# Spreading the projections of an attention unit over the unit before it, and writing the first stack rows with ScalarE

## What was changed

In each unit the projections now stand at fractions 0, 0.05, 0.12 and 0.2 of the unit's score work. A new step `split` (high part, low part, placement) stands apart from `proj`, at 0.08, 0.13, 0.22 and 0.32. The score pieces of the first half stand from 0.28 to 0.48, those of the second half from 0.50 to 0.91. For the first unit, six of the sixteen `value` steps are mixed with the projections. The first 32 partitions of every stack are written by ScalarE, four activations of 32 x 512 per projection, from `rc`; the second copy of the high part stays with SyncE (4 DMAs), and the low rows are placed by 4 DMAs that GpSimd issues. In phase A the steps are put in another order on all engines, and the DMAs that clear DRAM and load `out_w` are issued once the gathers are done.

```diff
 # phase A, TensorE
-                for n in range(0, 4):
-                    embed(n)
+                embeds(0)
                 combine(0)
                 turn("r", 1)
+                combine(1)
+                embeds(1)
                 turn("s", 0)
...
 # phase A, SyncE
                 const["load"](sp)
+                for g in range(GT):
+                    sp.wait_ge(gathered[g], QT * 16)
+                const["clear"](sp)
...
         def prepare():
-            out = [(1.6, ("proj", p)) for p in range(PROJ)]
-            for p, (qt, h, s) in enumerate(pieces):
-                out.append((0.1 + min(QB, (qt + 1) * P - s) * 1.05e-3, ("score", p)))
-            return out + [(0.3, ("combine", 0)), (1.5, ("maxima", 0))]
+            out = [(t, ("proj", p)) for p, t in enumerate((0.0, 0.05, 0.12, 0.2))]
+            out += [(t, ("split", p)) for p, t in enumerate((0.08, 0.13, 0.22, 0.32))]
+            for k, (start, end) in enumerate(((0.28, 0.48), (0.50, 0.91))):
+                own = [p for p, (qt, _, _) in enumerate(pieces) if qt // SPB == k]
+                cost = [0.25 + min(QB, (pieces[p][0] + 1) * P - pieces[p][2]) / QB for p in own]
+                for i, p in enumerate(own):
+                    out.append((start + (end - start) * sum(cost[:i]) / sum(cost), ("score", p)))
+            out += [(0.92, ("combine", 0)), (0.925, ("maxima", 0))]
+            return sorted(out, key=lambda step: step[0])
...
         def units(step):
+            value = iter(range(TILES))
+            first = [("proj", 0), ("proj", 1), ("value", next(value)), ("split", 0), ("value", next(value)),
+                     ("proj", 2), ("split", 1), ("value", next(value)), ("proj", 3), ("value", next(value)),
+                     ("split", 2), ("value", next(value)), ("value", next(value)), ("split", 3)]
...
 # SyncE
-                    send(hi, 0)
-                    send(hi, 1 if j == 0 else 2)
-                    sp.wait_ge(lo_ok, n * PROJ + p + 1)
-                    send(lo, 2 if j == 0 else 1)
+                    row = 1 if j == 0 else 2
+                    for h in range(HPG):
+                        sp.dma_start(dst[row * DK:(row + 1) * DK, b, h, at].bitcast(F32),
+                                     hi[h * DK:(h + 1) * DK, j, :].bitcast(F32)).then_inc(stacked[j][k][b], 16)
...
 # GpSimd, behind the low part
+                        pool.wait_ge(lo_ok, n * PROJ + p + 1)
+                        for h in range(HPG):
+                            pool.dma_start((q3t, k3t)[j][row * DK:(row + 1) * DK, b, h, k * QB:(k + 1) * QB].bitcast(F32),
+                                           lo[h * DK:(h + 1) * DK, j, :].bitcast(F32)).then_inc(low_in[j][k][b], 16)
...
 # ScalarE
                         act.activation(hi[:, j, :], rc[:, j, :], ACT.Copy).then_inc(hi_ok, 1)
+                        at = slice(p // 2 * QB, (p // 2 + 1) * QB)
+                        for h in range(HPG):
+                            act.activation((q3t, k3t)[j][0:DK, b, h, at], rc[h * DK:(h + 1) * DK, j, :], ACT.Copy
+                                           ).then_inc(top_ok, 1)
...
 # TensorE, before the first score piece of a half
                             pe.wait_ge(stacked[j][qt // SPB][b], STACK * (n // 2 + 1))
+                            pe.wait_ge(low_in[j][qt // SPB][b], LOWS * (n // 2 + 1))
+                        pe.wait_ge(top_ok, (n * PROJ + 2 * (qt // SPB) + 2) * HPG)
```

More of the change, by code:

```diff
@@ L165, in _, with root_of @@
                     gather(n)
-                for g in range(GT):
+                def root_of(g):
                     at = slice(g * QT, (g + 1) * QT)
@@ L172, in _ @@
                     pool.tensor_tensor(rstd[:, at], var[:, at], nhalf[:, :], ALU.pow).then_inc(rstd_ok, 1)
+                for g in range(GT - 1):
+                    root_of(g)
                 for r in range(2):
@@ L181, in _ @@
                                              ).then_inc(wr_ok, 1)
+                root_of(GT - 1)
                 pool.wait_ge(wr_ok, 8)
@@ L241, in _, with embeds @@
                 turn("r", 0)
-                for n in range(0, 4):
-                    embed(n)
+                def embeds(g):
+                    for n in range(g * QT, (g + 1) * QT):
+                        embed(n)
+                embeds(0)
                 combine(0)
                 turn("r", 1)
+                combine(1)
+                embeds(1)
                 turn("s", 0)
-                for n in range(4, 8):
-                    embed(n)
-                combine(1)
                 turn("r", 2)
+                combine(2)
+                embeds(2)
                 turn("s", 1)
[L252 to L258, removed]
                 combine(3)
                 bias()
+                turn("r", 3)
+                embeds(3)
+                turn("s", 2)
                 turn("s", 3)
@@ L291, in _, with group @@
                 act.activation(wch[0:EMB + 1, 0, :], wc[0:EMB + 1, :], ACT.Copy).then_inc(wch_ok, 1)
+                def group(g):
+                    for n in range(g * QT, (g + 1) * QT):
+                        squares(n)
                 high("w", 0)
+                weight(0)
                 high("r", 0)
-                weight(0)
-                for n in range(0, 4):
-                    squares(n)
+                group(0)
+                weight(1)
+                high("r", 1)
                 act.wait_ge(b_in, 16)
                 act.activation(brh, brow, ACT.Copy).then_inc(brh_ok, 1)
-                high("r", 1)
-                weight(1)
+                group(1)
+                weight(2)
                 high("s", 0)
-                for n in range(4, 8):
-                    squares(n)
                 high("r", 2)
-                weight(2)
+                weight(3)
+                group(2)
                 high("s", 1)
[L307 to L313, removed]
                 for j in range(3):
@@ L316, in _ @@
                     act.activation(wq[:, 0, j * D:(j + 1) * D], pw[j][0:EMBX, :], ACT.Copy).then_inc(wqh_ok, 1)
+                high("r", 3)
+                group(3)
+                high("s", 2)
                 high("s", 3)
@@ L363, in _ @@
                 low("w", 0)
+                weight(0)
                 low("r", 0)
-                weight(0)
+                weight(1)
+                low("r", 1)
                 dve.wait_ge(brh_ok, 1)
                 dve.tensor_tensor(brl, brow, brh.bitcast(F32), ALU.subtract).then_inc(brl_ok, 1)
-                low("r", 1)
-                weight(1)
+                weight(2)
                 scaled(0)
@@ L384, in _ @@
                                       wq[:, 0, j * D:(j + 1) * D].bitcast(F32), ALU.subtract).then_inc(wql_ok, 1)
+                low("r", 3)
+                scaled(2)
+                low("s", 2)
+                scaled(3)
                 low("s", 3)
@@ L419, in phase_b @@
         hi_ok = sem("hi_ok")
+        top_ok = sem("top_ok")
         lo_ok = sem("lo_ok")
         stacked = [[[sem(f"stacked{j}{k}{b}") for b in range(BATCH)] for k in range(2)] for j in range(2)]
+        low_in = [[[sem(f"low_in{j}{k}{b}") for b in range(BATCH)] for k in range(2)] for j in range(2)]
         v_ps = sem("v_ps")
@@ L445, in phase_b @@
         PROJ = 2 * NQ
-        STACK = 3 * HPG * 16
+        STACK, LOWS = HPG * 16, HPG * 16
         pieces = [(qt, h, s) for qt in range(TPB) for h in range(HPG) for s in range(0, (qt + 1) * P, QB)]
@@ L460, in prepare @@
         def prepare():
-            out = [(1.6, ("proj", p)) for p in range(PROJ)]
-            for p, (qt, h, s) in enumerate(pieces):
-                out.append((0.1 + min(QB, (qt + 1) * P - s) * 1.05e-3, ("score", p)))
-            return out + [(0.3, ("combine", 0)), (1.5, ("maxima", 0))]
+            out = [(t, ("proj", p)) for p, t in enumerate((0.0, 0.05, 0.12, 0.2))]
[7 more added lines that the diff above has]
+            return sorted(out, key=lambda step: step[0])
         def attend(with_next):
-            FROM, TO = 0.02, 0.93
-            ready = prepare() if with_next else [(1.0, ("out_w", c)) for c in range(DC)]
-            total = sum(c for c, _ in ready)
+            ready = prepare() if with_next else [(0.1 + 0.2 * c, ("out_w", c)) for c in range(DC)]
             work = sum(QB - offset(i) for i in range(NB))
-            plan, done, at, parts = [], 0.0, 0.0, []
+            plan, at, parts = [], 0.0, []
             for i in range(NB):
@@ L477, in attend @@
                     at += (QB - offset(i)) / HPG / work
[L478 to L481, removed]
+                    while ready and ready[0][0] <= at:
+                        plan.append(ready.pop(0)[1])
                     if h == 1 and i > 0:
@@ L495, in phase_b @@
         for _, (kind, what) in prepare():
-            if kind == "combine":
+            if kind in ("combine", "split"):
                 continue
@@ L505, in units @@
         def units(step):
-            n_value = 0
```

(53 more changed lines are left out.)

## What the kernel has to compute

```python
h = (emb[x] @ W + b) * sqrt(512)
qkv = layernorm(h) @ W_qkv.T + b_qkv            # 16 heads, 3 x 32 each
q, k = rope(q), rope(k)                         # x*cos + rotated(x)*sin
attn = softmax(causal(q @ k.T / sqrt(32)))
h = h + (attn @ v) @ W_out.T + b_out
h = h + experts(layernorm(h))                   # shared expert and top 3 of 7
```

## The kernel as it stood

| | before |
|---|---|
| median of 3 runs | 1552.71 us |
| the profiled execution, its time / its span | 1548.22 us / 1546.6 us |
| mean granted TensorE clock | 0.875 |
| TensorE (PE) busy | 1312.7 us, 85% |
| VectorE (DVE) busy | 580.1 us, 38% |
| ScalarE (ACT) busy | 481.5 us, 31% |
| GpSimd (POOL) busy | 363.9 us, 24% |
| placements of high rows by SyncE | x256, 64 KB, 2.0 us from issue to landing |
| placements of low rows by SyncE | x128, 64 KB, 2.0 us from issue to landing |

### One profiled run, no edit

One profiled execution on the slowest core, in us unless ns is written; L12 is line 12 of the kernel. 1 busy time (PEld: TensorE's weight loads), 2 busy tenths in 40 slices (PEclk: granted clock), 3 DMA queues, 4 the chain that ended last, 5 costly groups with the idle time before them and its releaser, 6 DMA issues. The chain is left out here.

```text
span 1546.6 us, 21528 instructions
## 1 busy us (share of the span) xinstructions
PE 1312.7 (85%) x6704; PEld 908.3 (59%) x6705; DVE 580.1 (38%) x1026; ACT 481.5 (31%) x866; POOL 363.9 (24%) x379
## 2 busy tenths in 40 slices
PE   2659796979697969798987988778999899989996
PEld 1446443434343434344876866657888688868884
DVE  2225263637363636453453612243222322232221
ACT  2312242424242424254332212243223222322221
POOL 6030202020202111100101357322222223223221
PEclk8655597969696979798998999889999999999998
DMA  9020303030303030302321474655333433343332
GB/s 161 10 66 17 76 8 82 1 82 2 82 1 82 8 75 10 74 2 70 129 102 48 51 123 42 133 179 142 54 61 59 124 54 61 61 122 58 60 59 35
DMA packets 72485, 103.21 MB, mean 67 GB/s; under 512 B 27286, under 2 KB 27542, under 8 KB 72292
## 3 DMA queue, kind: packets, MB, share of 16 engines
q1 hardware_dynamic: 53668, 64.99, 16.1%
q0 software_dynamic: 16448, 33.18, 13.5%
q10 hardware_dynamic: 2304, 4.20, 1.4%
HBM read 49.62 MB, written 27.37 MB: 50 GB/s over the span
## 5 line engine op out<-in xcount | busy, mean ns | idle before, releaser
L750 DVE TENSOR_REDUCE b_mx<-b_ring 128x1 f32<-128x512 f32 (+3 forms) x384 | 201.1, 553 | 210.8 <-PE b_ring L633 172.8
L714 ACT ACTIVATE b_e<-b_sc_t 128x512 f32<-128x512 f32 (+3 forms) x384 | 179.8, 488 | 228.0 <-PE b_sc_t L653 132.1
L630 PE MATMUL b_ring<-W 96*128 96x512 f32 (+3 forms) x384 | 155.1, 454 | 78.8 <-issue 78.8
L44 PE MATMUL e_ps_g<-W,e_xh 128*128 (+1 forms) x560 | 188.0, 418 | 14.3 <-DVE W L811 10.8
L44 PE MATMUL e_ps_y<-W,e_hh 128*128 (+1 forms) x560 | 183.0, 408 | 17.1 <-DVE e_hl L1546 11.4
L650 PE MATMUL b_sc_t<-W 97*128 97x512 f32 (+3 forms) x384 | 164.8, 455 | 25.3 <-ACT b_e L714 22.7
L650 PEld LDWEIGHTS b_sc_t<-W 97*128 97x128 f32 x384 | 77.5, 208 | 167.6 <-ACT b_e L714 115.9
L44 PE MATMUL e_ps_u<-W,e_xh 128*128 (+1 forms) x560 | 172.5, 389 | 0.0
L630 PEld LDWEIGHTS b_ring<-W 96*128 96x128 f32 x384 | 90.2, 245 | 86.2 <-issue 84.1
L1355 POOL DMA_INDIRECT v<-xn,e_pairs x54 | 63.1, 1169 | 316.8 <-issue 227.2
L1541 DVE TENSOR_TENSOR v<-e_ps_u,v 128x512 f32<-128x512 f32 x70 | 48.3, 690 | 224.7 <-PE e_ps_u L44 224.6
(11 more groups left out here) (203 smaller groups left out, 1817.0 us busy)
## 6 DMA issues: line engine op xcount, KB each, us to landing
W<-W SPq DMA_DIRECT2D x256, 64.0 KB, 2.0
stage<-in_w SPq DMA_DIRECT2D x14, 1024.0 KB, 11.0
W<-b_lo SPq DMA_DIRECT2D x128, 64.0 KB, 2.0
stage<-in_wg SPq DMA_DIRECT2D x7, 1024.0 KB, 10.4
out<-c_h SPq DMA_DIRECT2D x16, 256.0 KB, 2.1
xn<-c_xn SPq DMA_DIRECT2D x16, 256.0 KB, 2.0
v<-xn ACTq DMA_DIRECT2D x16, 256.0 KB, 4.9
out<-v POOLq DMA_DIRECT2D x16, 256.0 KB, 7.1
```

Source lines behind the costliest of these rows:

```text
L44: last = pe.matmul(out, l, r, start=(i == 0), stop=(i == len(terms) - 1))
L630: mm = pe.matmul(out[:, 0:w], q3t[0:KS, b, h, qt * P:(qt + 1) * P], k3t[0:KS, b, h, s:s + w], start=True, stop=not diag)
L714: act.activation(e[:, j % (2 * HPG), 0:w], sc_t[j % ST][:, 0:w], ACT.Exp, scale=SCALE).then_inc(ex, 1)
L750: dve.tensor_reduce(out, ring_bank(("score", what))[:, 0:w], AXX, ALU.max).then_inc(mx_ok, 1)
```

## Timing with the edit

New time over old: 0.9352, so faster.

The changed kernel takes 1451.67 us (median of 4 runs, 1450.93 to 1455.18); the kernel before took 1553.25 us in the same comparison. The ratio is 0.9352, 95% interval 0.9331 to 0.9373, so 6.5% less time.

A forecast was written before the change was run, and what follows sets the result against it. The prediction took TensorE, working in order and idle before each half's first score piece, as attention's limit. It summed 78.8 (waits) + 35 (clock) + 10 (start) - 20 (ScalarE) = 104 us gained, so 1449 us, range 1412 to 1492.

The forecast's parts named there:

- the stack waits nearly gone: Attention, TensorE before each half's first score piece: moving score pieces some 9 us behind the second split saves 78.8 us.
- A second gain is the clock: Attention, TensorE: without the gaps the granted clock rises to about 0.93, saving some 5 us a unit, 35 us over seven.
- I add 3 us a unit, 20 us: Attention: sixteen more ScalarE activations a unit hold the exponentials back, so TensorE waits longer; a cost of 20 us.
- The low rows' issue by GpSimd is hidden: Attention: GpSimd issuing the DMAs that place the low rows was claimed hidden; no cost entered the sum.
- Phase A and the values mixed into the first unit give about 10 us: Kernel start: phase A and the value steps mixed into the first attention unit together gain about 10 us.
- the first unit's wait: First attention unit: TensorE's longest wait before score pieces, 11.8 us, part of the 78.8 us expected nearly gone.

## Review

### Why the prediction was right in its time and wrong in part of its reasons

The prediction said 1449 us, 1412 to 1492, from four terms: waits before the score pieces gone, a higher clock, a cost for ScalarE's new work, and a small gain at the start. Measured were 1451.67 us, 101.6 us less than before. A stack holds for each head three groups of 32 rows: the high part twice, called here the first rows and the second copy, and the low part once, the low rows. Score pieces are TensorE's steps that read the stacks, one set for each half of the sequence. "Seven units" is the stretch from the first unit's table of maxima to the eighth's.

**The main cause.** In the profiles 77.5 of the 93.1 us gained lie in seven of the eight attention units, 31.2 us in phase A and the preparation of the first unit. In the units the kernel before stood still because SyncE had 48 placement DMAs to issue per attention unit, at 0.63 us from one to the next, back to back for 31.6 us, and TensorE's score pieces of the first half need the first 24 of them, those of the second half all 48. Taking sixteen of them off SyncE cut seven units from 522.6 us to 474.1 us with the old order kept, and from 519.2 to 441.6 us with the new order. The bytes stayed the same; in the old order, with GpSimd issuing the low rows, they moved at 139 GB/s instead of 97 while the stacks were filled. Which engine took them over hardly matters: first rows on ScalarE or low rows on GpSimd or both gave 445.2, 441.6 and 445.1 us for the seven units in the new order.

**"The change puts the first half's score pieces 0.15 of a unit behind the second split ... the stack waits nearly gone."** The size was right, 78.8 us to none, the reason was wrong. This is the step that failed: the new order was taken as what hides the waits. With the new order and all placements still on SyncE, the waits were 65.8 us (67.1 before), seven units took 519.2 us instead of 522.6, and the kernel took 1517.21 us. What that kernel gained over the one before is almost all phase A and the first unit: the first table of maxima came at 125.6 us instead of 153.4. And the old order with the new placement had no stack waits either (seven units in 475.1 us), so for these waits the new order was neither enough nor needed. The distance between split and score in the plan only helps if the issuing queue can empty in it: it starts 12 us into the unit in either order, and 24 issues of 0.63 us need 15 us more. Once SyncE has 32 issues or fewer, the order does give 30 to 33 us in seven units: 475.1 to 445.1 us with ScalarE writing the first rows, 474.1 to 441.6 us with SyncE placing them. So order and queue together make the 77.5 us: neither the order alone (3.4 us) nor the shorter queue alone (48 us) reaches it. The issue times stood in the trace of the kernel before, on SyncE's own queue; the prediction looked at TensorE's waits only.

The Trainium skill, "DMA: Bandwidth & Descriptors", section "Anatomy of one DMA", says that a DMA's fixed cost of about 2 us is dominated by the latency of completion and not by setup. It says so of DMAs that GpSimd issues. For one DMA this case's trace agrees with the 2 us (2.0 us from issue to landing on either queue), but how they divide was not measured; for 48 in a row on SyncE it was the 0.63 us of each issue, 31.6 us in sum, that set the end.

**"A second gain is the clock ... to about 0.93 ... 35 us."** Right in kind, too large. The granted clock went from 0.81 to 0.88 over seven units, and TensorE's busy time fell by 20.7 us. It still falls after the waits for ScalarE's bursts: in one unit of the kernel after, TensorE waited 4.0 us, until 199.6 us, for an exponential behind one high part and four activations. The projection matmuls that followed at 204.3 us ran three in 1.48 us, against 0.86 us at 191.0 us. The granted clock of the two stretches was 1.00 (2.4 GHz) before the wait and 0.50 (1.2 GHz) behind it; it is the first number behind the busy times:

```profile
190.00:193.00 3.00, 2.98 (x13) 2.09 (x12) 3.00 (x8) 1.05 (x3) 0.00 (x0) 1.00 0.00 0
199.60:206.00 6.40, 5.70 (x16) 2.61 (x17) 0.95 (x3) 5.87 (x11) 5.55 (x9) 0.50 0.50 124
```

**"ScalarE ... I add 3 us a unit, 20 us."** The waits for exponentials grew by 10.2 us in seven units (22.0 to 32.2). Against the same kernel without the activations they are 20 us more (12.3 to 32.2), so the cost was sized well; the other changes, the new order above all, took about half of it off again. But with the first rows placed by SyncE the kernel took 1454.81 us, no difference that the runs resolve: ScalarE's part is a trade, not a gain.

**"The low rows' issue by GpSimd is hidden."** Inside the units it is: with the low rows issued by SyncE instead, seven units took 445.2 us against 445.1. At the end of attention it is not. The stretch from attention's last copy to phase C's first matmul grew from 6.0 to 16.5 us; it was 6.0 us in each of the three kernels without GpSimd DMAs in attention and 16.4 to 16.5 us in each of the five with them. In the trace the time stands on GpSimd's own sequencer, 10.96 us against 0.48 us before, between its last multiplication and its first instruction of phase C, and TensorE, ScalarE and SyncE start phase C together with it. The kernel with the low rows on SyncE took 1444.53 us, 7 us less than the change. What GpSimd does in this time, and whether it grows with the number of its DMAs, was not tried. The Trainium skill, "DMA: Bandwidth & Descriptors", section "SWDGE vs HWDGE vs iDMA", gives plain transfers to the queues of SyncE and ScalarE; by that rule the low rows belong on SyncE, and the run agrees: the kernel that did so was 7 us faster.

**"Phase A and the values mixed into the first unit give about 10 us."** Too small. Phase A fell from 85.2 to 63.6 us and the first unit's preparation from 70.7 to 61.1 us, 31.2 us together, where the prediction had 10 plus the 11.8 us of the first unit's wait. With phase A alone put back the kernel took 1472.40 us, so 20.7 us of it are phase A and reach the end. With the old order of attention put back the first unit's preparation took 69.5 us, so of its 9.6 us some 8 us come from the order of the steps in it. In the profile of the kernel before, TensorE waited 12.1 us once for gathered rows and 13.0 us in three waits for scaled rows; after, the first is gone and the second is 6.3 us. Whether the later issue of the clearing DMAs or the order of the steps did that was not separated.

The errors offset each other. In the profiles the start gave 9 us more than was counted (31.2 against 10 and 11.8) and ScalarE cost 10 us less; against that the clock gave 14 us less, the end of attention took 10.5 us that were not in the sum, and phase C and the experts 5 us. That the time came out within 3 us of the forecast is in part luck.

### What to carry to other kernels

When TensorE waits for transfers, read the timeline of the queue that issues them before moving steps apart: a queue that issues without a gap can be what limits, as here, and a longer distance in the plan does not help until the number of issues is smaller. Count issues per unit, not only bytes or the landing time of one. Once the queue has slack, spreading the bursts of other engines over the unit pays separately, and which engine takes the issues over matters little, as long as what it does at a stage's end is looked at too.

### What the runs showed of the hardware

- SyncE took 0.63 us from one issue to the next for DMAs of 64 KB issued in a row, and 31.6 us for 48 of them; GpSimd was busy 0.50 us for each of its own. Either landed after 2.0 us in the median.
- Behind a stage in which GpSimd issued 128 of these DMAs the next stage began 10.5 us later (16.5 against 6.0 us from the last copy to the next stage's first matmul), in all five kernels with them and in none of the three without, though the last of them had been issued more than 80 us before.
- ScalarE took 624 ns to copy 32 x 512, for three of the four heads to other partitions than it read, and 630 ns to copy 128 x 512: a quarter of the partitions, the same time.
